# Attention with queries on the partitions: a masked maximum in one pass, turned probabilities, values in four column tiles

### What is the reference?

```python
def attn(x, w_qkv, b_qkv, w_out, b_out):          # x: (2, 1024, 1024), 32 heads of 32
    q, k, v = split(x @ w_qkv.T + b_qkv)
    scores = q @ k.T / sqrt(32) + slope[head] * arange(1 - S, 1)      # ALiBi, by key
    scores = where(query >= key, scores, -1e9)
    return (softmax(scores) @ v) @ w_out.T + b_out

def ffn(x, w1, w2, w3):                           # hidden 2752
    dq = [nf4_quant_dequant(w) for w in (w1, w2, w3)]   # 16 levels, blocks of 64
    return (silu(x @ dq[0].T) * (x @ dq[1].T)) @ dq[2].T

x = x + layernorm(attn(layernorm(x), ...))
x = x + layernorm(ffn(layernorm(x), ...))
```

### Which lines change?

The second, key-major score pass is gone. For each head, the query-major scores go to three banks of PSUM (one for the first 128 queries, two for the last 128). One VectorE `tensor_tensor_reduce` per query tile adds the mask, writes the negated masked scores to SBUF and leaves the negated maximum. ScalarE takes the exponential there, in place, and accumulates the row sums. TensorE turns the probabilities (12 blocks of 128 x 128 for each head) into two banks; VectorE copies one third and ScalarE two thirds of them to SBUF. Once for each group the value products run, four heads in four column tiles of 32, and the inverted sums are spread to the value rows by 8 small products. The ones beside the values, the turned maxima, the mask products and the eight copies of each group's sums and values out of PSUM are gone. Loads of heads have two slots in place of three. The weights that place the plane pieces are new: with the loop counts of the schedule, the attention events had 232.4 of 675.8 before and have 259.6 of 703.0 after (by hand from the tables and loops, with some 334 pieces to place).

```diff
-WEIGHT = {"heads": 0.0, "ones": 10.0, "ln_turn": 1.0, "v": 2.6, "k": 2.6, "q": 2.6, "max": 0.56, "max_turn": 0.6,
-          "scores": 0.56, "values": 0.72, "out_products": 2.6, "out_sums": 4.0, "out_norm": 4.0, "x2_turn": 3.0,
+WEIGHT = {"ln_turn": 1.0, "v": 2.6, "k": 2.6, "q": 2.6, "heads": 0.0, "first_heads": 10.0, "scores": 2.0, "prob_turn": 1.6,
+          "values": 4.0, "out_products": 2.6, "out_sums": 4.0, "out_norm": 4.0, "x2_turn": 3.0,
           "turn": 0.9, "gate_up": 2.6, "down": 1.3}
...
+    def turned(m, pieces):
+        for x in pieces:
+            add("prob_turn", m, x)
+        for x in pieces:
+            add("prob_out", m, x)
+    for m in range(HEADS + 2):
+        g, i = divmod(m, G4)
+        if m < HEADS:
+            add("scores", m)
+            add("peak", m)
+        if 0 < m <= HEADS:
+            turned(m - 1, (0, 1))
+        if m < HEADS:
+            add("exp", m)
+        if 0 < m <= HEADS:
+            turned(m - 1, (2,))
+        if g > 0 and i == 0:
+            add("inverse", g - 1)
+            if g + 1 < HG:
+                add("heads", g + 1)
+        if g > 0 and i == 1:
+            add("values", g - 1)
+            if g + 1 < HG:
+                add("values_in", g + 1)
+        if 0 < g < HG and i == 2:
+            for e in ("inverse_out", "finish", "att_hi", "att_lo"):
+                add(e, g - 1)
...
-HEAD_SLOTS = 3
-MAX_UNITS = 3 * G4
+HEAD_SLOTS = 2
...
+    UNIT, PROBS, TURNED = 3, 2, 5
...
-        SCORE_BANKS, MAX0, MAX_BANKS, OUT = (0, 1, 5), 2, 2, 4
+        SCORES, TURN_BANK, TURN_BANKS, OUT = 0, 3, 2, 5
+        TAKER = "DAA"
...
+                    elif e == "scores":                                    # TensorE
+                        for o in range(OT):
+                            wait(pe, masked, OT * (m - 1) + o + 1)
+                            for keys in range(o + 1):
+                                op = nc.tensor.matmul(k.psum[:, SCORES + o + keys, :], qs[0:SUM_ROWS, s, i, o * P:(o + 1) * P],
+                                                      ks[0:SUM_ROWS, s, i, keys * CH:(keys + 1) * CH], start=True, stop=True)
+                            op.then_inc(scored, 1)
+                    elif e == "prob_turn":
+                        pe.wait_ge(exped, OT * m + min(x, 1) + 1)
+                        if n >= TURN_BANKS:
+                            wait_taken(pe, *divmod(n - TURN_BANKS, UNIT))
+                        for b in range(KEY_TILES):
+                            op = nc.tensor.transpose(k.psum[:, TURN_BANK + n % TURN_BANKS, b * P:(b + 1) * P],
+                                                     probs[:, m % PROBS, x * CH + b * P:x * CH + (b + 1) * P], k.ident[:, :])
+                        op.then_inc(prob_turned, 1)
+                    elif e == "values":
...
+                        for t in range(TT):
+                            first, count = (0, 2) if t < KEY_TILES else (1, 1)
+                            for i in range(G4):
+                                rows_of = slice(i * HD, (i + 1) * HD)
+                                op = nc.tensor.matmul(k.psum[rows_of, OUT, first * P:OWN], v_in_use[:, g % 2, t, rows_of],
+                                                      key_block((G4 * g + i) % TURNED, t, first, count),
+                                                      start=t == 0, stop=t == TT - 1)
+                        op.then_inc(used, 1)
+                        pe.wait_ge(inv_ready, g + 1)
+                        for o in range(OT):
+                            for i in range(G4):
+                                op = nc.tensor.matmul(k.psum[i * HD:(i + 1) * HD, OUT, OWN + o * P:OWN + (o + 1) * P],
+                                                      inv_sum[:, g % 2, i, o:o + 1].broadcast_to([P, HD]), k.ident[:, :],
+                                                      start=o == 0, stop=o == OT - 1)
+                        op.then_inc(inv_turned, 1)
...
-                        nc.scalar.activation(probs[:, n % 4, :, skip:OWN], bank[:, :, skip:OWN], ACT.Exp).then_inc(exped, 1)
+                    elif e == "exp":                                       # ScalarE
+                        for o in range(OT):
+                            act.wait_ge(masked, OT * m + o + 1)
+                            wait(act, inv_ready, m // G4 - 1)
+                            part = probs[:, s, o * CH:(2 * o + 1) * CH]
+                            nc.scalar.activation(part, part, ACT.Exp, bias=neg_max[:, s, o:o + 1], scale=-1.0,
+                                                 accum_out=sums[:, m // G4 % 2, m % G4, o:o + 1]).then_inc(exped, 1)
+                    elif e == "prob_out" and TAKER[at[1]] == "A":
+                        wait(act, used, (m - TURNED) // G4 + 1)
+                        nc.scalar.activation(probs_t[:, m % TURNED, x * CH:(x + 1) * CH],
+                                             k.psum[:, TURN_BANK + n % TURN_BANKS, :], ACT.Copy).then_inc(prob_out["A"], 1)
...
+                    elif e == "peak":                                      # VectorE
+                        wait(dve, prob_turned, UNIT * (m - PROBS + 1))
+                        for o in range(OT):
+                            dve.wait_ge(scored, OT * m + o + 1)
+                            columns = (o + 1) * CH
+                            V.tensor_tensor_reduce(probs[:, s, o * CH:o * CH + columns],
+                                                   k.psum[:, SCORES + o:SCORES + 2 * o + 1, :].rearrange("p b c -> p (b c)"),
+                                                   k.mask[:, 2 * CH - columns:2 * CH], -1.0, -MASKED, ALU.add, ALU.min,
+                                                   neg_max[:, s, o:o + 1]).then_inc(masked, 1)
+                    elif e == "prob_out" and TAKER[at[1]] == "D":
+                        wait(dve, used, (m - TURNED) // G4 + 1)
+                        V.tensor_copy(probs_t[:, m % TURNED, x * CH:(x + 1) * CH],
+                                      k.psum[:, TURN_BANK + n % TURN_BANKS, :]).then_inc(prob_out["D"], 1)
```

More of the change, by code:

```diff
@@ L190, in other_work @@
     events += follow
[L192 to L235, removed]
@@ L237, in other_work @@
-    last = [("invert", HG - 1, c) for c in range(INVERTS)] + [(e, HG - 1) for e in ("finish", "att_hi", "att_lo")]
+    for g in range(HEAD_SLOTS):
+        add("heads", g)
+        add("values_in", g)
+    add("first_heads")
+    def turned(m, pieces):
[25 more added lines that the diff above has]
+                add(e, g - 1)
@@ L238, in other_work @@
+    add("scores_done")
+    last = [(e, HG - 1) for e in ("inverse_out", "finish", "att_hi", "att_lo")]
     for t in range(KT + 1):
@@ L570, in identities @@
 def identities(pool, k):
[L571 to L576, removed]
+    k.nc.gpsimd.memset(k.ident[:, :], 0.0).then_inc(k.cleared, 1)
+    pool.wait_ge(k.cleared, 1)
+    k.nc.gpsimd.affine_select(out=k.ident[:, :], in_=k.ident[:, :], compare_op=ALU.not_equal, fill=1.0, base=0,
+                              pattern=[[-1, P]], channel_multiplier=1).then_inc(k.ident_ready, 1)
 def set_up(dve, k, nf4):
@@ L638, in make @@
         V.memset(self.rows[:, 2:4, :].bitcast(F32), 1.0).then_inc(self.step, 1)
-        V.tensor_scalar(k.mask_q[:, :], self.key_row[:, :], self.query_col[:, :], MASKED, ALU.is_gt,
+        V.tensor_scalar(k.mask[:, CH:2 * CH], self.key_row[:, :], self.query_col[:, :], MASKED, ALU.is_gt,
                         ALU.mult).then_inc(self.step, 1)
-        for s in range(RANGE // P):
-            V.tensor_scalar(k.mask_k[:, s, :], self.query_row[:, :], self.key_col[:, s:s + 1], MASKED, ALU.is_lt,
-                            ALU.mult).then_inc(self.step, 1)
         dve.wait_ge(self.step, 1)
         V.tensor_copy(self.rows[:, 0, :], self.bias[:, :]).then_inc(self.step, 1)
-        dve.wait_ge(self.step, 4 + RANGE // P)
+        dve.wait_ge(self.step, 4)
         V.tensor_tensor(self.rows[:, 1, :], self.bias[:, :], self.rows[:, 0, :].bitcast(F32),
@@ L708, in main @@
             att_hi, att_lo = sb("att_hi", [P, HG, OWN], F32R), sb("att_lo", [P, HG, OWN], F32R)
[L709 to L713, removed]
+            probs = sb("probs", [P, PROBS, UNIT * CH], F32)
+            probs_t = sb("probs_t", [P, TURNED, UNIT * CH], F32)
+            neg_max, sums = sb("neg_max", [P, PROBS, OT], F32), sb("sums", [P, 2, G4, OT], F32)
+            inv_sum, inv_rows = sb("inv_sum", [P, 2, G4, OT], F32), sb("inv_rows", [P, OWN], F32)
+            v_in_use = sb("v_in_use", [P, 2, TT, P], F32)
             att = sb("att", [P, OWN], F32)
@@ L745, in main @@
         v_stored, k_stored, q_stored = ([sem(f"{n}_stored{s}") for s in range(2)] for n in "vkq")
-        ones_set = sem("ones_set")
         heads_in, v_in = [sem(f"heads_in{s}") for s in range(HEAD_SLOTS)], [sem(f"v_in{s}") for s in range(2)]
[L748 to L754, removed]
+        scored, masked, exped, prob_turned = sem("scored"), sem("masked"), sem("exped"), sem("prob_turned")
```

(128 more changed lines are left out.)

90 lines of the change are left out of this document (8 added, 82 removed).

### Where does the old version spend its time?

The page is one execution under the profiler, slowest core; times in us unless marked ns, Lnnn a source line. Parts: engine busy times, 40 slices in busy tenths (PEclk is TensorE's granted clock), DMA queues, the critical chain, the costliest instruction groups (busy, mean ns, idle before and its releaser), DMA issues.

```text
span 1080.4 us, 21936 instructions; the slowest of 8 cores (1069.6 to 1080.4 us)
## 1 busy us (share of the span) xinstructions
PE 953.6 (88%) x8545; PEld 691.1 (64%) x8576; DVE 783.9 (73%) x1174; ACT 771.1 (71%) x914; POOL 246.5 (23%) x368
## 2 busy tenths in 40 slices
PE   2779999999994699899899887928999999989995
PEld 2668887676773255555455454616888888877774
DVE  8867756566665588788789774896786787776734
ACT  3546567676687199979889887847877897867731
POOL 2212222222113122222223221341222222222100
PEclk9889999999998599899899887968999999999998
DMA  7625544656677957737745325427655565634440
GB/s 223 181 62 139 150 120 139 195 156 195 180 211 159 228 154 174 169 99 158 155 113 160 99 59 157 156 59 237 184 182 156 172 194 168 195 120 150 143 137 39
DMA packets 75143, 165.51 MB, mean 153 GB/s; under 512 B 7776, under 2 KB 29984, under 8 KB 75040
## 3 DMA queue, kind: packets, MB, share of 16 engines
q1 hardware_dynamic: 75040, 164.11, 54.5%
HBM read 113.22 MB, written 50.86 MB: 152 GB/s over the span
## 4 chain that ended last, share of the span: by engine, by line
PE 73%; DVE 12%; issue 5%; ACT 4%; DMA 3%; another core or an unknown queue 1%; POOL 1%; DVEq 0%; SPq 0%; ACTq 0%; POOLq 0%
PE psum L950 34%; PE psum L541 18%; PE psum L945 7%; PE psum L1058 5%; DVE nf_dve_plane L515 4%; PE psum L1036 4%; DMA w_raw<-in_wqkv 2%; PE psum L1072 2%; PE psum L1011 2%; DVE neg_max L1313 2%; ACT nf_act_plane L505 1%; PE psum L1020 1%; DVE stats_parts L374 1%; ACT weighted L1177 1%
## 5 line engine op out<-in xcount | busy, mean ns | idle before, releaser
L505 ACT ACTIVATE nf_act_plane<-nf_raw,bounds 128x1024 fp8e4<-128x1024 f32 x528 | 575.0, 1146 | 140.1 <-PE psum L541 134.8
L515 DVE TENSOR_SCALAR nf_dve_plane<-nf_raw 128x1024 f16<-128x1024 f32 x462 | 326.1, 743 | 0.7 <-POOL nf_raw L471 0.7
L471 POOL TENSOR_TENSOR nf_raw<-nf_raw,nf_inv 128x1024 f32<-128x1024 f32 x66 | 126.3, 1913 | 673.9 <-DVE nf_inv L465 673.8
L541 PE MATMUL psum<-nf_act_plane,steps 64*64 64x512 f16 x2112 | 215.9, 399 | 9.1 <-ACT nf_act_plane L505 4.6
L541 PE MATMUL psum<-nf_dve_plane,steps 64*64 64x512 f16 x1848 | 189.2, 399 | 0.7 <-DVE nf_dve_plane L515 0.6
L556 DVE SCALAR_TENSOR_TENSOR nf_dq<-psum,nf_top_turned 128x1024 f32<-128x1024 f32 x66 | 79.5, 1205 | 98.5 <-PE psum L541 98.3
L1379 DVE TENSOR_TENSOR f_lo<-psum,f_hi 128x1024 fp32r<-128x1024 f32 x66 | 80.4, 1218 | 52.6 <-ACT f_hi L1201 52.6
L484 POOL TENSOR_SCALAR nf_top_turned<-nf_top 64x8 f32<-64x8 f32 x264 | 100.6, 381 | 32.6 <-POOL nf_raw L471 13.9
L541 PEld LDWEIGHTS psum<-nf_act_plane,steps 64*64 64x64 f16 x2112 | 64.3, 111 | 67.1 <-issue 18.1
L1201 ACT ACTIVATE f_hi<-psum 128x1024 fp32r<-128x1024 f32 x66 | 67.2, 1017 | 52.5 <-PE psum L945 52.5
L1313 DVE TENSOR_REDUCE neg_max<-psum 128x1 f32<-128x512 f32 x96 | 64.5, 677 | 53.4 <-remote 33.5
(11 more groups left out here) (104 smaller groups left out, 1604.3 us busy)
## 6 DMA issues: line engine op xcount, KB each, us to landing
nf_raw<-in_w SPq DMA_DIRECT2D x66, 512.0 KB, 5.0
dq_dram<-nf_dq SPq DMA_DIRECT2D x132, 256.0 KB, 3.4
back<-dq_dram SPq DMA_DIRECT2D x66, 512.0 KB, 4.3
w_raw<-in_wqkv SPq DMA_DIRECT2D x24, 512.0 KB, 6.3
ks<-k_hi_dram SPq DMA_DIRECT2D x16, 512.0 KB
rows<-in_x SPq DMA_DIRECT2D x8, 512.0 KB, 6.0
v_dram<-v_part SPq DMA_DIRECT2D x16, 256.0 KB, 3.6
k_hi_dram<-k_hi SPq DMA_DIRECT2D x8, 512.0 KB, 3.0
```

The lines of the kernel that those rows point to most:

```text
L471: self.nc.gpsimd.tensor_tensor(blocks, blocks, self.inv[:, s, :].unsqueeze(2).broadcast_to([P, NB, QB]), ALU.mult).then_inc(self.scaled, 1)
L505: self.nc.scalar.activation(signs, self.raw[:, n % self.RAW, :], ACT.Sign, bias=self.bounds[:, b:b + 1], scale=-UNTIE if b < ZERO else UNT ...
L515: self.nc.vector.tensor_scalar(self.dve_plane[:, q % self.BY_DVE, :], self.raw[:, n % self.RAW, :], BOUNDS[b], STEP_VALUE[b], ALU.is_le if ...
L541: op = self.nc.tensor.matmul(self.psum[self.half(c), self.BANK + r, :], self.steps[self.half(r), self.bound(*at), :], plane[self.half(r), ...
```

### How fast was the old version?

| | |
|---|---|
| three runs | 1082.06 us median (1079.12 to 1083.63) |
| profiled execution | 1082.48 us; span of the profiled (slowest) core 1080.4 us |
| busy share of the span | PE 88%, VectorE (DVE) 73%, ScalarE (ACT) 71%, GpSimd (POOL) 23% |
| chain that ended last | PE 73%, DVE 12%, issue 5%, ACT 4%, DMA 3% |

### Faster or slower?

About level: a run takes 0.32% less time than it did.

The changed kernel takes 1077.71 us (median of 19 runs) against 1080.92 us for the kernel before (19 runs): a ratio of 0.9968, 95% interval 0.9955 to 0.9982. That is 0.3% faster, 3 us where 11 were forecast; the time lies inside the forecast range. In some executions the cores of one die run at a lower granted clock and take longer, so the times given here are medians of all runs and the ratios are of the runs without such a die.

The account below looks back on a forecast made before the run. The prediction took ScalarE, which gets no relief, to set the attention stage's time. Attention gains 5 us and the other stages give back 6, together about 11 off, for 1071 us, 8 times in 10 between 1053 and 1089.

Parts of the forecast that it names:

- What bounds the stage before: Attention: no engine stands alone; in 37 us TensorE is busy 35.66, ScalarE 36.00, VectorE 32.97.
- estimated saving on TensorE of 64 us: Attention: TensorE's own attention work falls from 24 us a group of four heads to 16, for eight groups.
- ScalarE's load: Attention: ScalarE gets no relief; its attention work goes from 11.3 to some 12 us a group, 295 us in all with planes.
- price of a plane: Attention: a ScalarE plane takes about 1.1 us, and a piece holds 1.6 of them.
- 36 us a group: Attention: ScalarE's need per group of four heads, 14.2 x 1.75 + 12 us, less a little overlap.
- the waits: Attention: 4 to 5% of waits on top of ScalarE's 295 us make 308, against about 313 before.
- way to a slower kernel: Attention: five hand-overs per head between in-order queues cost ScalarE 2 us more a group, giving 1090 us; chance of slower 0.19.
- what the moved pieces give back: Stages around attention, where TensorE is full: 9 pieces leave, at 0.69 us each, giving back 6 us.

### Why was the prediction half right: the way, but not where the time went?

**The main cause.** The changed kernel turns each head's probabilities in thirds on TensorE (a turn is four 128 x 128 transposes) and copies each third out of its bank. Between these steps the engines' queues also hold pieces of "plane" work, the background dequantising of FFN weights: a piece is three planes, made by ScalarE and VectorE and summed on TensorE. The whole gain of 0.3% comes from the new placement of these pieces, and none from the new attention. With the old attention and only the weights changed (9 more of the 330 pieces in the attention stage) the kernel took 1073.02 us, a ratio of 0.9924; with the new attention and the old placement it took 1081.16 us, a ratio of 1.0006. The new attention takes 61 us of work from TensorE and still makes its stage some 9 us longer at either placement (309.9 to 319.3 us at the old one, 323.5 to 332.1 at the new), because its steps pass between in-order queues and wait there. The wait that was shown to cost most is that for the copy of the first third of turned probabilities, which VectorE does behind the plane work placed at two points, and for which TensorE's third turn and everything behind it stand. With that copy moved forward past one of these points (0.76 of a piece on average), and nothing else, the kernel took 1057.66 us, a ratio of 0.9795. Its stage then took 311.1 us, 12 less than with the old attention and as many pieces: the new attention does pay, once the copy is not late.

**What bounds the stage before.** The prediction said that TensorE, ScalarE and VectorE were all near full in attention, and that a relief of TensorE alone would not shorten the stage. Both fit what was measured. Its estimated saving on TensorE of 64 us (8 groups of heads, 24 us down to 16 each) was measured as 60.7.

**ScalarE's load.** The prediction gave ScalarE 295 us of work in the stage. Measured are 295.9 us busy on the slowest core; 190 planes at 1.05 us from start to start and 12.0 us of attention work for each of 8 groups come to as much. Part of this agreement is luck. The prediction divided wrongly (119 pieces in 8 groups are 14.9, not 14.2, which by its own formula makes 305 us), its price of a plane, 1.1 us, was a little high, and the two errors cancelled. Its "36 us a group" also does not give 295, which is 36.9 a group.

**The step that failed: the waits.** The prediction added 4 to 5% of waits to ScalarE's 295 us, which made a stage of 308. The stage took 332.1. On the slowest core ScalarE was idle for 38.7 us of it, 13% of its load; 21.3 us were waits for turns and 11.3 waits for TensorE's plane sums, which stand in the same queue as the turns. The prediction's way to a slower kernel named this mechanism (hand-overs between in-order queues with single banks) but priced it at 2 us a group more; measured are 3 (24 us in 8 groups). It also added that nothing would come back elsewhere, which did not hold. With the copy moved forward the stage took 311.1 us and ScalarE was idle for 17.6, 6% of its load, so that an allowance not far from 4 to 5% fits this stage when its order is right.

That ScalarE's load alone set the pace fell as a theory: with a third of the copies moved from ScalarE to VectorE, ScalarE had 14.1 us less work and the stage took 335.0 us in place of 332.1. That run also gave VectorE 21.6 us more, so by itself it does not say what set the pace instead; the moved copy does, as it changed nobody's work. The Trainium skill (Trainium Architecture — The Big Picture, What this means for kernel authors) says that a matmul on TensorE does not block a copy on VectorE unless a semaphore stands between them. The trace agrees, as VectorE worked on through the time in which TensorE stood still, and it shows the other side: here semaphores stand between the turns and the copy in both directions, and a copy of 0.68 us that starts 5.8 us after the start of the turn that fed it (560.29 and 566.08 us) held TensorE for 4.01 us.

**The second term mis-sized: what the moved pieces give back.** Nine pieces left the other stages, and each was priced at 0.69 us, TensorE's plane sums alone, for 6 us. Measured are 20.6 us with the old attention and 18.6 with the new, some 2 us a piece on average, for a price of 13.6 and 12.8 us in the attention stage, some 1.5 a piece. The average hides how unevenly it came. With the new attention the four pieces fewer before the first scores gave 4.5 us, the one piece fewer in output projection and norms 6.7, and the four fewer in the FFN stage 7.4; with the old attention it was 2.7, 10.4 and 7.5. One piece does not hold so much work. In output projection and norms TensorE's wait for VectorE's normalised rows is shorter (us in all, times, longest; the kernel before, then the changed one):

```profile
PE psum L945 <- DVE flat L391: 17.2, 2, 14.6
...
PE psum L929 <- DVE flat L381: 9.4, 1, 9.4
```

So where a piece falls seems to matter more there than how many there are, but no run isolated it. In the FFN stage the sums explain 2.3 us of the return (1204 products before, 1164 after, at 0.69 us for 12), and TensorE's waits fell from 5.6 to 3.0 us; where the rest lies was not isolated. The price of 0.69 was read where TensorE is 100% busy and leaves out all such waits.

**Together.** Forecast were 5 us off in attention and 6 off elsewhere. Measured were 22 more in attention and 25 fewer elsewhere: two large misses that nearly cancel. That the total lay inside the range was luck, as it did so for neither of the reasons given.

### What carries over to other kernels?

When a change takes work from one of several full engines, write down for one unit of work which queue waits for which, and what stands ahead of each hand-over in its queue: put the copy that frees a bank ahead of filler work, not behind it. Here one such step forward was worth 1.7%. A wait shown on an engine with spare time is not a cost in itself; compare the waits of the engine that is nearest to full. And where a change mixes a new algorithm with a new balance, run the square of the two: here the balance alone (0.9924) was better than the two together (0.9968).

### What did the runs show that was not expected?

- TensorE's wait for VectorE's copies hardly moved (71.6 to 68.1 us) when the copy of the first third was moved forward, though the stage became 21 us shorter. The waits that moved were ScalarE's, 46.8 to 26.1 us.
- Background work costs more than its share of the busiest engine: a plane piece cost some 1.5 us in either attention and some 2 us on average in the stages around it, though TensorE's own share of it is 0.69 us. The average is uneven, as one piece fewer in output projection and norms went with 7 to 10 us.
- An accumulated output is an instruction of its own: each exponential is followed by a read of the accumulator of 193 ns on ScalarE (64 of them, 12.4 us busy, about 0.1 us each from start to start), each masked maximum by one of 81 ns on VectorE. The Trainium skill (VectorE: DVE Perf Modes, Two Vector instructions with no wait between them) says for VectorE that an operation which also writes out its accumulator is two instructions; this trace agrees and shows the same on ScalarE.
- TensorE had less work in attention, and its granted clock was lower. Busy us and instructions of PE, PEld, DVE, ACT and POOL, granted clock, DMA share and GB/s, for the kernel before and the changed one:

```profile
370.00:640.00 270.00, 246.25 (x2293) 142.19 (x2323) 221.79 (x356) 234.46 (x340) 73.41 (x100) 0.93 0.57 139
...
370.00:640.00 270.00, 193.37 (x2127) 111.28 (x2123) 215.68 (x368) 244.64 (x332) 72.79 (x97) 0.84 0.51 133
```

TensorE was busy 246.25 us of these 270 at a clock of 0.93, then 193.37 at 0.84, an average between its levels of 1.2 and 2.4 GHz. What that cost was not isolated.
